# Edge logits taken from widened value projections in a four-layer graph kernel, and a new instruction order

## The edit

The two edge ends of layers 0 and 3 become extra columns of the value projections (130 columns a graph in place of 128 in layer 0, 140 in layer 3, where a column for the softmax sum is also among them). GpSimd splits them into three BF16 parts with four small instructions a layer, TensorE transposes both ends in BF16, ScalarE copies them out, VectorE spreads them, and one BF16 product makes the sum. Residual adds and the layer 0 projection go by halves, transposes start on the half that is ready, and the first halves of two scalings go from VectorE to ScalarE. The layer 2 mask is made from the layer 3 mask. The last two groups have a third way for their heads. The table of due times is replaced throughout, and preparation steps become single entries of it.

```diff
+VAL0 = P + ENDS
+HV = ENDS + HEAD_C
+HT = HV + 1
+VAL3 = HEADS * HT
+ACT_NORMS = ("ne", "nf",)
...
+                if k >= GROUPS - SHARED:
+                    idle = (k + SHARED) % CHAINS
+                    self.odd, self.odd_free = own_bank[idle], before(k, CHAINS - SHARED)
+                    self.heads_at = [(self.own, self.c, 0), (self.odd, self.c, 1), (odd_bank[self.e], idle, 0)]
...
-                t.matmul(own[:, :], w12[:, 1, :], flat(x0T[l]), start=True, stop=False, skip_group_check=True)
-                for g in range(PER_GROUP):
-                    t.matmul(cut(own, g), x0T[l][:, g, :], w12[:, 0, :], start=False, stop=False, skip_group_check=True)
...
+                for end in range(ENDS):
+                    last = t.matmul(cut(own, end), side(e_parts0[e], end), ident_h[:], start=True, stop=True)
+                last.then_inc(S["l0_eT"], 1)
                 yield "l0_z"
+                t.matmul(own[:, :], e_rows0[e][:, 1, :], flat(e_rhs0[e]), start=True, stop=False)
+                t.matmul(own[:, :], big_gat[:], flat(pos_m1[l]), start=False, stop=True).then_inc(S["l0_z"], 1)
...
-                yield "l3_ep"
-                for g in range(PER_GROUP):
-                    last = t.matmul(own[:, 0:P], slots3[:, g, :], xT[c][:, g, :], start=g == 0, stop=g == PER_GROUP - 1,
-                                    skip_group_check=True)
-                for part, diag in ((1, diag1), (2, diag2)):
-                    yield f"l3_d{part}"
-                    t.matmul(own[:, 0:P], diag[:], e_part[e][:, part - 1, :], start=False, stop=True,
-                             skip_group_check=True).then_inc(S[f"l3_d{part}"], 1)
...
+                first_part = own_step(g_.tensor_copy(slots(parts, 0, heads), logits))
+                rest = own_step(g_.tensor_tensor(left, logits, slots(parts, 0, heads), ALU.subtract))
+                second_part = own_step(g_.tensor_copy(slots(parts, 1, heads), left))
+                g_.tensor_tensor(slots(parts, 2, heads), left, slots(parts, 1, heads), ALU.subtract).then_inc(S[layer + "_split"], 1)
...
+                for half in range(2):
+                    yield "l0_res", half
+                    add_half("l0_res", half, sc[c], sc[c], x0[l])
...
+                for g in range(HALF):
+                    last = nc.scalar.activation(dst[:, g, :], src[:, g, :], ACT.Copy, scale=rstd[u.c][:, g:g + 1])
...
-                v.tensor_scalar(one_m[c][:], adj[l][:], 1.0, None, ALU.is_equal).then_inc(S["masks"], 1)
+                v.tensor_scalar(ones_in_h3(c), one_m1[c][:], 1.0, None, ALU.add).then_inc(S["l2_one"], 1)
```

More of the change, by code:

```diff
@@ L375, in graph_layers_kernel @@
         h_pT = [(pT[c], xT[c]) for c in range(CHAINS)]
-        e_part = tiles(SHARED, "e_part", [P, PARTS, P], BF16)
-        e_lhs = tiles(SHARED, "e_lhs", wide, BF16)
-        e_rhs = tiles(SHARED, "e_rhs", wide, BF16)
+        e_col0 = tiles(SHARED, "e_col0", [P, ENDS, PER_GROUP])
+        e_left0 = tiles(SHARED, "e_left0", [P, ENDS, PER_GROUP])
+        e_left3 = tiles(SHARED, "e_left3", [P, ENDS, PER_GROUP, HEADS])
+        e_parts0 = tiles(SHARED, "e_parts0", [P, ENDS * (P + PARTS0)], BF16)
+        e_parts3 = tiles(SHARED, "e_parts3", [P, ENDS * (P + PARTS3)], BF16)
+        e_rows0 = tiles(SHARED, "e_rows0", [P, ENDS, P], BF16)
+        e_rows3 = tiles(SHARED, "e_rows3", [P, ENDS, P], BF16)
+        e_rhs0 = tiles(SHARED, "e_rhs0", wide, BF16)
+        e_rhs3 = tiles(SHARED, "e_rhs3", wide, BF16)
         def quarters(bank):
@@ L388, in mean_of, with slots, side, ones_of @@
             return stats[c][:, g // 2, g % 2, 1:2]
+        def slots(tile, part, heads):
+            ends = tile[:].rearrange("p (d w) -> p d w", d=ENDS)[:, :, 0:P].rearrange("p d (g s) -> p d g s", g=PER_GROUP)
+            return ends[:, :, :, part * heads:part * heads + heads]
+        def side(tile, end):
+            return tile[:, end * P:(end + 1) * P]
+        def ones_of(tile, end, parts):
+            at = 0 if end else parts
+            return side(tile, end).rearrange("p (g s) -> p g s", g=PER_GROUP)[:, :, at:at + parts]
+        def of_graph(g):
+            return slice(g * SLOT, (g + 1) * SLOT)
+        def ends3(c):
+            return h3[c][:, :, :, 0:ENDS].rearrange("p g h d -> p d g h")
+        def bias_of(k):
+            return bias_f[:, k * P:(k + 1) * P]
+        bias_f3 = bias_f[:, BIASES * P:BIAS_W].rearrange("p (h k) -> p h k", h=HEADS)
+        def ones_in_h3(c):
+            return h3[c][:].rearrange("p g h k -> p g (h k)")[:, :, 0:P]
         def m2_of(c):
@@ L414, in graph_layers_kernel, with before @@
         S = {name: sem(name) for name in names}
+        def before(k, back):
+            return max(k - back + 1, 0)
         class Group:
@@ L431, in nth @@
                 return at if step is None else step + at
-        def before(k, back):
-            return max(k - back + 1, 0)
         def interleave(programs):
@@ new lines, in look @@
+                prep(v.tensor_scalar(bias_of(2), bias_of(2), 0.5 / ROOT, None, ALU.mult))
+                yield "prep_selectors", 4
+                prep(v.tensor_scalar(bias_f3[:, :, ENDS:HV], bias_f3[:, :, ENDS:HV], 1 / ROOT, None, ALU.mult))
+                yield "prep_biases", 0
+                dve.wait_ge(S["prep_act"], 12)
+                for k in range(2):
+                    if k:
+                        yield "prep_biases", 1
+                    prep(v.tensor_tensor(bias_of(k), odd_bank[1][:, (1 + k) * P:(2 + k) * P], bias_of(k), ALU.add))
@@ L618, in step, with norm_stats_halves @@
                 op().then_inc(S[name], 1)
+            def norm_stats_halves(u, norm, after, src):
+                for half in range(2):
+                    yield norm + "_stats", half
+                    dve.wait_ge(S[after], u.nth(2, half))
+                    last = v.bn_stats(stats[u.c][:, half, :, :].rearrange("p a s -> p (a s)"),
+                                      src[:, HALF * half:HALF * half + HALF, :].rearrange("p g k -> p k g"))
+                last.then_inc(S[norm + "_stats"], 1)
             def norm_stats(u, norm, after, src):
@@ L676, in group @@
                     dve.wait_ge(S["l1_sp"], before(u.k, LOADS))
-                if u.k >= CHAINS:
-                    dve.wait_ge(S["l2_out"], before(u.k, CHAINS))
-                v.tensor_scalar(zero_m[l][:], adj[l][:], 0.0, -1.0, ALU.is_equal, ALU.mult)
-                v.tensor_scalar(one_m[c][:], adj[l][:], 1.0, None, ALU.is_equal).then_inc(S["masks"], 1)
+                v.tensor_scalar(zero_m[l][:], adj[l][:], 0.0, -1.0, ALU.is_equal, ALU.mult).then_inc(S["masks"], 1)
+                for half in range(2):
+                    yield "l0_ends", half
+                    dve.wait_ge(S["l0_val"], u.nth(2, half))
+                    if not half and u.k >= SHARED:
+                        dve.wait_ge(S["l0_split"], before(u.k, SHARED))
+                    v.tensor_copy(e_col0[e][:, :, HALF * half:HALF * half + HALF],
+                                  u.own[:, 0:HALF * VAL0].rearrange("p (g k) -> p g k", g=HALF)[:, :, P:VAL0].rearrange("p g d -> p d g")
+                                  ).then_inc(S["l0_ends"], 1)
+                yield "l0_rhs"
+                if u.k >= SHARED:
+                    dve.wait_ge(S["l0_z"], before(u.k, SHARED))
+                step(u, "l0_rhs", ["l0_row"], lambda: v.tensor_tensor(
+                    e_rhs0[e][:], e_rows0[e][:, 0, :].unsqueeze(1).broadcast_to(wide), graph_sel[:], ALU.mult))
                 yield "one_mask"
@@ L762, in heads @@
             def heads(u, g):
-                c, d = u.c, g % 2
-                z = u.odd if d else u.own
+                c, way = u.c, g % len(u.heads_at)
+                z, at, d = u.heads_at[way]
                 outs = z[:, 0:HEADS * HS].rearrange("p (h k) -> p h k", h=HEADS)
@@ L823, in norm_half, with split @@
                                  ALU.mult).then_inc(S[norm + "_y"], 1)
-            def group(u):
-                c, l = u.c, u.l
-                yield "l0_res"
-                pool.wait_ge(x_loaded[l], u.loaded)
-                add_to(u, "l0_res", ["l0_gated"], sc[c], sc[c][:], x0[l][:])
+            def split(u, layer, after, logits, left, parts, heads):
+                yield layer + "_p0"
+                for producer, count in after:
+                    pool.wait_ge(S[producer], count)
+                first_part = own_step(g_.tensor_copy(slots(parts, 0, heads), logits))
+                yield layer + "_left"
+                pool.wait_ge(S["pool_own"], first_part)
+                rest = own_step(g_.tensor_tensor(left, logits, slots(parts, 0, heads), ALU.subtract))
+                yield layer + "_p1"
+                pool.wait_ge(S["pool_own"], rest)
+                second_part = own_step(g_.tensor_copy(slots(parts, 1, heads), left))
+                yield layer + "_p2"
+                pool.wait_ge(S["pool_own"], second_part)
```

(176 more changed lines are left out.)

470 lines of the change are left out of this document (264 added, 206 removed), and 188 rows, old and new, of the table AT.

## What the kernel has to compute

```python
# layer 0: graph attention, one head
Wh = h @ W;  e = leaky(Wh@a1 [:,None] + Wh@a2 [None,:])
attention = softmax(where(adj > 0, e, -9e15));  elu(attention @ Wh)
# layer 1: scaled dot attention with mask adj != 0, then two dense layers with swish and layer norms
# layer 2: gated relational sum; a relation above 1 never occurs in this data, so only adj == 1 is left
vals = (x@Wl + b) * sigmoid(g + bg);  relu(onehot(adj == 1)^T @ vals)
# layer 3: graph attention, four heads of 32 channels
h = x @ W.T + b                        # split into heads
logits = leaky(h.a_src [:,None] + h.a_dst [None,:]);  softmax over j where adj == 1;  probs @ h
# after every layer
x = layernorm(x + layer(x))
```

## The kernel as it stood

| quantity | value |
|---|---|
| time, median of 3 runs | 499.01 us (497.2 to 499.94) |
| the profiled execution's own time | 497.07 us |
| its span in the profile | 495.3 us |
| TensorE matmul busy | 436.3 us (88%) |
| VectorE busy | 410.4 us (83%) |
| ScalarE busy | 369.4 us (75%) |
| GpSimd busy | 302.2 us (61%) |
| mean granted TensorE clock | 0.968 |

### Its profile

The page is one execution under the profiler, slowest core; times in us unless marked ns, Lnnn a source line. Parts: engine busy times, 40 slices in busy tenths (PEclk is TensorE's granted clock), DMA queues, the critical chain, the costliest instruction groups (busy, mean ns, idle before and its releaser), DMA issues.

```text
span 495.3 us, 9484 instructions
## 1 busy us (share of the span) xinstructions
PE 436.3 (88%) x3215; PEld 378.3 (76%) x3255; DVE 410.4 (83%) x996; ACT 369.4 (75%) x1070; POOL 302.2 (61%) x411
## 2 busy tenths in 40 slices
PE   5997778999998899989989999979998789997763
PEld 3975667889887787877978878868788779876543
DVE  3989999898999878789988799888786898877642
ACT  1786967668897699895787869888897667688550
POOL 0037589965766944559785564567776986642122
PEclk9999999999999999999999999999999999899855
DMA  8746500000012200101111010000000000000000
GB/s 319 238 134 203 175 24 23 1 4 0 23 44 87 86 23 3 53 12 47 44 44 44 2 44 1 23 24 1 23 1 23 1 3 2 23 2 23 21 23 21
DMA packets 12446, 23.41 MB, mean 47 GB/s; under 512 B 1504, under 2 KB 1760, under 8 KB 12384
## 3 DMA queue, kind: packets, MB, share of 16 engines
q1 hardware_dynamic: 11664, 21.24, 13.1%
q10 hardware_dynamic: 720, 1.39, 0.7%
HBM read 18.43 MB, written 4.19 MB: 46 GB/s over the span
## 4 chain that ended last, share of the span: by engine, by line
DVE 28%; POOL 26%; PE 20%; ACT 16%; issue 5%; DMA 2%; another core or an unknown queue 1%; ACTq 0%; SPq 0%; DVEq 0%; POOLq 0%
POOL rstd L817 12%; DVE stats L624 4%; DVE h_nmax L771 4%; PE own_bank L1069 3%; ACT qT L1009 3%; POOL sc L801 3%; DVE val L768 2%; ACT pr L912 2%; POOL t L851 2%; ACT pr L1009 2%; DVE sc L768 2%; PE odd_bank L1236 2%; PE own_bank L1080 2%; POOL veps L813 2%; PE own_bank L1236 2%
## 5 line engine op out<-in xcount | busy, mean ns | idle before, releaser
L817 POOL TENSOR_TENSOR rstd<-veps,half_pow 128x4 f32<-128x4 f32 x112 | 118.3, 1057 | 6.3
L906 ACT ACTIVATE xT<-own_bank 128x512 f32<-128x512 f32 x80 | 47.6, 605 | 21.3 <-PE own_bank L1069 20.8
L813 POOL TENSOR_SCALAR veps<-stats 128x4 f32<-128x4 f32 x80 | 22.1, 277 | 62.2 <-DVE stats L624 62.0
L851 POOL TENSOR_TENSOR t<-t,res 128x512 f32<-128x512 f32 x16 | 20.6, 1285 | 46.7 <-DVE t L777 46.7
L801 POOL TENSOR_TENSOR sc<-sc,x 128x512 f32<-128x512 f32 x16 | 20.9, 1309 | 42.3 <-DVE sc L696 42.3
L1009 ACT ACTIVATE pr<-sc,h_nmax 128x128 f32<-128x128 f32 x128 | 41.2, 405 | 7.1 <-DVE h_nmax L771 6.9
L1009 ACT ACTIVATE qT<-val,h_nmax 128x128 f32<-128x128 f32 x128 | 41.0, 403 | 1.5 <-DVE h_nmax L771 1.1
L624 DVE BATCH_NORM_STATS2 stats<-t 128x6 f32<-128x256 f32 x96 | 36.1, 418 | 7.0 <-POOL t L851 6.8
L624 DVE BATCH_NORM_STATS2 stats<-sc 128x6 f32<-128x256 f32 x96 | 36.1, 419 | 3.8 <-POOL sc L801 3.7
L1236 PE MATMUL odd_bank<-h,xT 128*128 128x33 f32 x256 | 35.2, 283 | 0.4 <-ACT xT L1013 0.4
L1080 PEld LDWEIGHTS own_bank<-w,xT 128*128 128x128 f32 x256 | 33.6, 192 | 1.8
(11 more groups left out here) (189 smaller groups left out, 1383.6 us busy)
## 6 DMA issues: line engine op xcount, KB each, us to landing
x0T<-xT_in SPq DMA_DIRECT2D x16, 256.0 KB, 3.6
adj<-adj_in SPq DMA_DIRECT2D x16, 256.0 KB, 3.1
x<-x_in SPq DMA_DIRECT2D x16, 256.0 KB, 2.8
scan<-adj_in SPq DMA_DIRECT2D x16, 256.0 KB, 2.9
out<-res SPq DMA_DIRECT2D x16, 256.0 KB, 2.0
work<-weights_in ACTq DMA_DIRECT2D x1, 768.0 KB, 5.7
bias_f<-biases_in ACTq DMA_DIRECT2D x1, 320.0 KB, 7.6
first<-first_in SPq DMA_DIRECT2D x1, 256.0 KB, 3.3
```

Source lines behind the costliest of these rows:

```text
L813: ins = g_.tensor_scalar(veps[c][:], m2_of(c), eps, None, ALU.add)
L817: g_.tensor_tensor(rstd[c][:], veps[c][:], half_pow[:], ALU.pow).then_inc(S[norm + "_rstd"], 1)
L851: g_.tensor_tensor(t1[c][:], t1[c][:], res[c][:], ALU.add).then_inc(S["l3_res"], 1)
L906: nc.scalar.activation(dst, src, func, **kw).then_inc(S[name], 1)
```

## Measured

The edit saved 3.7% of the run time.

The changed kernel takes 479.70 us (median of 4 runs, 478.87 to 483.62), beside 499.48 us (497.2 to 500.26) for the kernel before on the same chip. The ratio is 0.9627, with a 95% interval from 0.9564 to 0.969: 19.8 us or 3.7% faster. One further launch of the changed kernel (488.64 us) and, among the experiments, one of four of the changed kernel with an order made anew (501.01 us) ran in a slower state at a lower granted clock and are left out of all figures.

What follows compares the result with a forecast made beforehand. TensorE was taken as the fullest engine, 436.3 of 495.3 us, with only the last 31 us bound by waits. 499 - 35 (lighter TensorE) + 17 (more waiting) - 5 (tail) = 476 us, range 464 to 489.

Steps and rivals of the forecast that it cites:

- TensorE lighter by 35 us, to about 400 us: TensorE over the span: 59.8 us of product groups go, transposes, wide sums and wider projections come; about 35 us less.
- The lighter engine as the source of the gain: Whole kernel: the fullest engine, TensorE, falls by 35 us, taken off 499 us before 17 us are added back.
- Half of it given back, to waits: Three engines then stand near 395 us and wait for one another more, returning about 17 us of the 35.
- Halves and a third way save 4 to 6 us in the last 31 us: In the wait-bound tail, residual halves and a third way for the heads save 4 to 6 us of 31.
- VectorE 393, ScalarE 391, GpSimd 340 us: Busy times over the span: VectorE about 17 us less, ScalarE loses 17.8 and gains some 40, GpSimd gains 35.
- The stronger way to the other side: Four dependent small GpSimd instructions, queued with 1.06 us inverse roots, delay every group's logits: 506 us; slower given 0.09.

## Review

### Why the time fell, and why the prediction held

The forecast was 476 us, and 479.7 was measured. The total was right, in part by luck: most sizes in the middle of the account were near, but two errors in it, on where the gain comes from, met.

The order in which the engines take up the steps of all groups is a static table, and the change replaces it too. So some runs kept a table as it was, and others had a table made anew for their instructions by one and the same search, one table for each.

The main cause, so far as the runs show one, is the hand-over by halves: residual adds, norm statistics and transposes pass a tile on as two halves. Put alone into the kernel before, each pair of halves in the old place of the order, it took 492.1 us against 500.1, which is 8.0 us (6.4 by the ratio of the runs) of the 19.8. Undone in the changed kernel, with an order made anew on both sides, it cost 13.3 us (504.75 against 491.50). TensorE, 88% busy, waited ahead of the transposes of normed tiles for the half that GpSimd scales; with halves it starts on the other, and that idle time fell from 16.3 to 10.6 us.

The rest is not split as clearly. With an order from the same search the instructions of before took 507.6 us and those of the change 491.5, so the new instructions are about 16 us faster at equal effort for the order. The order that came with them beats that search by 11.8 us and the old one by 8.7, so some 3 us of the gain may lie in a better fitted order. The lighter edge logits gained nothing that this pair of orders can show: 490.2 us with the old ones and all the rest of the change, 491.5 with the new. With the best order on record for either, the difference is 10.5 us (490.2 and 479.7). An order as well fitted as the change's own was not made for the old logits, so what the logits are worth stays open between nothing and about 10 us.

Step by step:

- **TensorE lighter by 35 us, to about 400 us: right by the rows, and not where it ended.** The forecast took 59.8 us of products away and put back 14 us of transposes, 6 of wide sums and 3 to 4 of wider projections. Measured were 59.8, 9.2, 6.1 and about 12, which is 32 us less. But TensorE ended at 430.8 us and is still the fullest engine. The 436.3 us of before, from which the forecast counted, leave out an estimated 15 us at most of unrecorded products, and products that the change leaves alone took some 11 us longer.
- **The lighter engine as the source of the gain: the step that failed, as far as is known.** The forecast credited it with 18 us, 35 less 17 given back. With the order of the change kept, the old logits did cost 25.6 us, and the removed products of layer 0 as dead weight cost 26.6 us for 25.9 us of TensorE time. But there the rest was placed for the lighter engine. With an order made for either, the old logits cost nothing that shows, and at most 10.5 us with the best orders on record.
- **Half of it given back, to waits: too little in the pair of orders from one search.** By the rows the new logits spare TensorE 32 us there, but it was busy for 440.6 us with the old ones and 434.3 with the new: 26 us came back as TensorE time, before any wait. Part of that went through TensorE's clock. In one stretch of 62 us the kernel with the new logits had a granted clock of 0.89, the other 1.00, and a projection that both have took 421 ns a product against 275. How much of the whole is clock, how much less overlap of neighbouring products, and how much waits was not separated.
- **Halves and a third way save 4 to 6 us in the last 31 us: the halves gained elsewhere.** With the halves alone the last 31 us hold 80 products, against 79 before, and the 8.0 us came ahead of them, where each group hands its tile on several times. The end of the changed kernel is denser (107 products, 21.6 us of TensorE time in place of 16.7). The order has a part in this, since the same instructions in an order made anew have 92 products there, and so have the halves within the change's order, since without them it is 89; both of these ends ran at a granted clock of 0.50 in place of 0.61. All of the change but the logits, with an order of its own, has 108. What the third way for the heads gave was not tried.
- **VectorE 393, ScalarE 391, GpSimd 340 us: right within 4%.** Measured were 380.1, 387.6 and 335.9. VectorE came out 13 us lower because the scalings left to it got shorter: three groups with the same counts on both sides went from 47.8 to 35.0 us, one of them from 628 to 434 ns on average.
- **The stronger way to the other side, a stall on the hop through GpSimd, with 506 us:** it did not come about. GpSimd waits 19.2 us for the layer 0 columns that it splits, and has 30% of the span idle. Its share of the chain that ended last did rise, from 26% to 33%.
- **What stays open:** two scalings moved to ScalarE cost 13.4 us when moved back under the change's order; how much of that is misfit of the order is not known. The mask, the third way and the quality of the search were not separated. Each order made anew is one draw of a random search, so a difference of 1.3 us between two of them decides nothing, and one of 13 or 16 us rests on one draw a side.

The forecast held because two errors met: more was credited to the lighter TensorE than any pair of runs with orders of their own shows, and nothing to the halves ahead of the last 31 us and to the fit of the order.

### What to carry to other kernels

In a kernel whose engines all stand at 70% to 90% and whose order is a static table, undoing one part without a new order mixes the part's worth with the misfit: three undoings here cost 25.6, 20.4 and 13.4 us out of a gain of 19.8. Put the part alone into the old kernel, or give both sides an order from the same search, and better several orders each. And before work is taken off the fullest engine, look at what it waits for: handing tiles on by halves gained 6 to 8 us here without removing work, while 32 us less of TensorE work showed no gain between two orders from one search.

### What the runs showed of the hardware

**TensorE's clock falls inside a busy kernel, too, and longer runs go with a lower clock.** The changed kernel's runs had spans of 477.1, 477.3, 478.4 and 481.8 us at mean granted clocks of 0.971, 0.971, 0.965 and 0.961. With halves undone and an order made anew, the profiled run took 507.4 us at a mean of 0.919, with slices of 0.6 to 0.8 long before the end:

```profile
PEclk9989997999999999999999996998988998799655
```

At the end, from 468.7 to 481.8 us of the changed kernel, 0.50 was granted, the 1.2 GHz level, while TensorE was busy for 5.9 of 13.1 us. The Trainium skill, page "TensorE: Matmul & The Clock Gate", Part 1, says that the clock has two levels and is set by how busy TensorE has been of late; at the end the trace agrees. In the middle it agrees in part. Four stretches of the changed kernel with an order made anew (length, busy PE, PEld, DVE, ACT, POOL, clock, DMA share, GB/s):

```profile
402.00:404.00 2.00, 0.66 (x4) 0.42 (x4) 1.74 (x9) 1.25 (x6) 2.00 (x3) 0.89 0.00 0
404.00:414.00 10.00, 9.41 (x33) 6.00 (x33) 7.72 (x17) 5.33 (x15) 7.19 (x12) 0.51 0.07 27
414.30:424.10 9.80, 9.64 (x80) 8.78 (x80) 6.94 (x19) 8.70 (x25) 4.11 (x7) 1.00 0.01 3
424.10:427.10 3.00, 2.92 (x13) 2.70 (x13) 2.58 (x6) 0.57 (x2) 2.92 (x5) 0.50 0.02 5
```

The clock fell to the 1.2 GHz level at 404 us, after 2 us in which TensorE was busy for 0.66, and came back after 10 us with TensorE busy for 9.4. But it fell again at 424 us, after 9.8 us with TensorE busy for 9.6; what set that off is not shown. At the lower level 33 products took 9.4 us, at the upper 80 took 9.6. Eight products of one shape took 1.92 us at the one and 1.05 us at the other:

```profile
411.73 1.92 PE L1309 MATMUL own_bank<-gate,xT 128*128 128x128 f32 x8
...
414.56 1.05 PE L1309 MATMUL own_bank<-wl,xT 128*128 128x128 f32 x8
```

What had not been expected is the effect in the middle of the run: of two kernels with orders from one search, the one with less work for TensorE was granted less in its profiled run (0.941 against 0.973), so that part of what was removed came back as longer products.

**The same VectorE scaling took from 317 to 1307 ns.** One line of the kernel before and its counterpart of the changed kernel, in the view of one tile (count: shortest, median and longest in ns, first and last start, shapes):

```profile
L759 DVE TENSOR_SCALAR res<-t,stats,rstd x32: 317/633/1307, 128.7 to 491.9; 128x128 f32<-128x128 f32 x32
```

```profile
L885 DVE TENSOR_SCALAR res<-t,stats,rstd x32: 318/342/829, 137.1 to 478.4; 128x128 f32<-128x128 f32 x32
```

The shape is the same and the median nearly halves. It goes with the order and not with the instructions: the change's instructions in an order made anew had a median of 633 ns, and the old logits in the change's order 341. And it goes with what GpSimd does meanwhile. In the kernel before, 29 of the 32 ran for some of their time beside a GpSimd add, subtraction or scaling of 128x256 or more, with a median of 634 ns, and the other three took 317 to 342 ns. In the changed kernel 12 did, with a median of about 635 ns, and the other 20 took 318 to 371 ns, four of these beside little but a power of 128x4. The Trainium skill, page "SBUF — State Buffer", section "Who interferes with whom", says that VectorE and GpSimd share one pair of ports under an exclusive lock, and that this kind of instruction can take it when its operands meet certain conditions. The traces fit that; no run here took GpSimd away from beside it, so the cause is not shown. It was not the halves: without them, under the same order, the mean was 439 ns.

**A busy share says little about how good the time of such a kernel is.** All of the change but its logits had TensorE at 90% both when it took 505.3 us, under the change's order, and when it took 490.2, under one of its own; the changed kernel had it at 89% and took 479.7. The Trainium skill, page "Trainium Kernel Development and Optimization", section "Performance Expectations", calls matmul busy time a bad metric for how close a kernel is to its roofline. No roofline was measured here, but that the share did not tell these three runs apart fits it.
